# Attention denominators: pair sums in a buffer of their own, added up by accumulating transfers

**Profile.** One profiled execution on the slowest core, in us unless ns is written; L12 is line 12 of the kernel. 1 busy time (PEld: TensorE's weight loads), 2 busy tenths in 40 slices (PEclk: granted clock), 3 DMA queues, 4 the chain that ended last, 5 costly groups with the idle time before them and its releaser, 6 DMA issues. The chain is left out here.

```text
span 3105.5 us, 41981 instructions
## 1 busy us (share of the span) xinstructions
PE 2925.1 (94%) x13484; PEld 1817.4 (59%) x13484; DVE 2436.1 (78%) x3676; ACT 1722.1 (55%) x1852; POOL 1455.6 (47%) x822
## 2 busy tenths in 40 slices
PE   8999999999999998989998779999999999999996
PEld 6788777887787776668875434343433333333432
DVE  6888987888888877778987977786868787877821
ACT  5666676666775665666664024544444544544463
POOL 3455555555554433344633214444444445454564
PEclk9999999999999999999998679999999999999998
DMA  9999998999997886779986443332323324232220
GB/s 365 348 349 341 336 344 312 348 336 337 354 345 287 292 308 223 267 266 354 360 323 211 125 138 109 109 110 99 113 98 106 115 84 139 82 128 94 86 72 24
DMA packets 141213, 686.00 MB, mean 221 GB/s; under 512 B 14656, under 2 KB 20160, under 8 KB 75456
## 3 DMA queue, kind: packets, MB, share of 16 engines
q1 hardware_dynamic: 139296, 681.63, 61.5%
q10 hardware_dynamic: 1696, 1.58, 0.1%
HBM read 674.77 MB, written 2.10 MB: 218 GB/s over the span
## 5 line engine op out<-in xcount | busy, mean ns | idle before, releaser
L550 DVE TENSOR_TENSOR adj_lo<-raw,adj_hi 128x2048 fp32r<-128x2048 f32 x512 | 1205.3, 2376 | 242.4 <-ACT adj_hi L370 233.0
L370 ACT ACTIVATE adj_hi<-raw 128x2048 fp32r<-128x2048 f32 x512 | 978.6, 1916 | 493.8 <-DMA raw<-adj_t_dram 345.7
L932 POOL TENSOR_TENSOR E<-E 128x1024 f32<-128x1024 f32 x256 | 603.8, 2379 | 669.7 <-DVE mask_q L1220 555.1
L997 ACT ACTIVATE E<-psum 128x512 f32<-128x512 f32 x1024 | 577.4, 596 | 580.4 <-PE psum L1106 521.4
L1242 DVE CUSTOM_DVE_ANT_0 masked<-psum,mask_q 128x512 bf16<-128x512 f32 x896 | 578.6, 687 | 157.2 <-PE psum L1064 156.6
L450 PE MATMUL psum<-adj_hi,x_hi 128*128 128x512 f32 x2048 | 589.4, 410 | 39.7 <-POOL x_lo L333 21.9
L457 PE MATMUL psum<-adj_lo,x_hi 128*128 128x512 f32 x2048 | 556.7, 394 | 15.7 <-DVE adj_lo L550 15.2
L1106 PE MATMUL psum<-QB,K 98*128 98x512 f32 x1024 | 561.8, 584 | 0.0
L453 PE MATMUL psum<-adj_hi,x_lo 128*128 128x512 f32 x2048 | 558.1, 395 | 1.4 <-issue 1.4
L450 PEld LDWEIGHTS psum<-adj_hi,x_hi 128*128 128x128 f32 x2048 | 387.9, 192 | 150.2 <-issue 35.7
L457 PEld LDWEIGHTS psum<-adj_lo,x_hi 128*128 128x128 f32 x2048 | 386.3, 190 | 107.2 <-DVE adj_lo L550 26.4
(11 more groups left out here) (145 smaller groups left out, 1945.6 us busy)
## 6 DMA issues: line engine op xcount, KB each, us to landing
raw<-adj_t_dram SPq DMA_DIRECT2D x448, 1024.0 KB, 7.1
raw<-adj_dram SPq DMA_DIRECT2D x64, 1024.0 KB, 6.8
raw_q<-adj_dram SPq DMA_DIRECT2D x128, 512.0 KB, 4.5
raw_t<-adj_t_dram SPq DMA_DIRECT2D x128, 512.0 KB, 3.7
K<-E SPq DMA_DIRECT2D x96, 64.0 KB, 2.0
out_dram<-y SPq DMA_DIRECT2D x8, 256.0 KB, 2.5
w_sb<-weights_dram ACTq DMA_DIRECT2D x1, 960.0 KB, 8.5
X<-x_dram SPq DMA_DIRECT2D x1, 256.0 KB, 3.0
```

What stands on the lines that cost most here:

```text
L370: act.activation(adj_hi[:, slot, :], raw[:, slot, :], ACT.Copy, **sums)\
L550: nc.vector.tensor_tensor(adj_lo[:, slot, :], raw[:, slot, :], adj_hi[:, slot, :].bitcast(F32), ALU.subtract)\
L932: pool.tensor_tensor(E[:, q % 2, part_], E[:, q % 2, part_], E[:, 2 + q % 2, part_], ALU.add)\
L997: act.activation(E[:, exp_slot(t), h * CHUNK:(h + 1) * CHUNK], bank(h % 2), ACT.Exp)\
```

**Old kernel.**

| what | us |
|---|---|
| median of three runs (lowest, highest) | 3108.16 (3106.87, 3110.46) |
| the profiled execution | 3107.27 |
| its span in the profile | 3105.5 |
| TensorE matmuls busy | 2925.1 (94%) |
| VectorE busy | 2436.1 (78%) |
| ScalarE busy | 1722.1 (55%) |
| GpSimd busy | 1455.6 (47%) |
| accumulating matmuls with ones, first start to last start | 1855.3 to 3081.4 |

**Computes.**

```python
q, k, v = (x @ W + b).reshape(n, H, C)        # one each, H, C = 4, 32
attn = einsum('nhc,mhc->hnm', q, k) / sqrt(C)
neg = where(adj == 0, -inf, attn);  m = max(neg, axis=-1)
e = where(adj == 0, 0, exp(neg - m))
denom = sum(e, axis=-1)
out = einsum('hnm,mhc->hnc', e / where(denom == 0, 1, denom), v)
beta = sigmoid(concat([out, x_r, out - x_r]) @ Wb)   # x_r = x @ Ws + bs
return beta * x_r + (1 - beta) * out
```

**Patch.** GpSimd writes the sum of a pair into `E_pair`, the first pair of a chunk into `E_sum`. Pairs 1 to 14 are added to `E_sum` by a transfer that accumulates, issued by GpSimd, one for each half of 512 KB; the sum of the next pair waits until it has landed. Pair 15 stays in `E_pair`. TensorE multiplies both buffers with ones once a chunk, at t = 1 and t = 3 of the next chunk. The copy of the denominators, the division and what follows move by two tiles, the store by four. To make room, `denom` and `mixed` are kept in `beta`, and `masked` has two slots in place of four.

```diff
+        E_pair = sb("E_pair", [P, HEADS * CHUNK])
+        E_sum = sb("E_sum", [P, HEADS * CHUNK])
-        masked = sb("masked", [P, 4, CHUNK], BF16)
+        masked = sb("masked", [P, 2, CHUNK], BF16)
-        denom = sb("denom", [P, CHUNK])
-        mixed = sb("mixed", [P, CHUNK])
+        sum_in = [sem(f"sum_in{s}") for s in range(2)]
+        MOVED = PAIRS - 2
-        DIVIDE_AT, ..., NORM_AT = (4, 5, 6, 8), 9, 10, 12, 13, 14, 16
+        DIVIDE_AT, ..., NORM_AT = (6, 7, 8, 10), 11, 12, 14, 15, 16, 18
...
 # GpSimd, pair q, half hp
                             pool.wait_ge(exp_done, HEADS * (NT * c + 2 * q + 1) + 2 * hp + 2)
-                            pool.wait_ge(summed, NT * c + 2 * q + 1)
+                            if q == 0 and c > 0:
+                                pool.wait_ge(counted, 2 * (c - 1) + 1)
+                            elif q == 1 and c > 0:
+                                pool.wait_ge(counted, 2 * c)
+                            elif q > 1:
+                                pool.wait_ge(sum_in[hp], 16 * (MOVED * c + q - 1))
                             pool.wait_ge(mask_t_ready, min(PAIRS * c + q + 3, PAIRS * NC))
                             pool.wait_ge(mask_q_ready, min(4 * (QT * (c + 1) + 1) + q + 2, 4 * NT))
-                            pool.tensor_tensor(E[:, q % 2, part_], E[:, q % 2, part_], E[:, 2 + q % 2, part_], ALU.add)
+                            pool.tensor_tensor((E_pair if q else E_sum)[:, part_], E[:, q % 2, part_],
+                                               E[:, 2 + q % 2, part_], ALU.add).then_inc(pair_added, 1)
+                            if 1 <= q <= MOVED:
+                                pool.wait_ge(pair_added, 2 * (PAIRS * c + q) + hp + 1)
+                                pool.dma_start(E_sum[:, part_], E_pair[:, part_], accum_op=ALU.add)\
+                                    .then_inc(sum_in[hp], 16)
...
 # ScalarE, tile t: before it writes its slot of E
-                            if t % 2 == 0 and h == 0:
-                                at_least(act, counted, PAIRS * c + q - 1)
-                            if t % 2 == 1 and h == 0:
+                            if h == 0:
                                 at_least(act, summed, NT * c + t - 3)
-                            if t % 2 == 1 and h % 2 == 0:
+                            if h % 2 == 0:
                                 at_least(act, pair_added, 2 * (PAIRS * c + q - 2) + h // 2 + 1)
...
 # TensorE
-                def count_pair(c, q):
-                    pe.wait_ge(pair_added, 2 * (PAIRS * c + q + 1))
+                def count(c, part):
+                    if part == 0:
+                        for hp in range(2):
+                            pe.wait_ge(sum_in[hp], 16 * MOVED * (c + 1))
+                        at_least(pe, denoms_read, c)
+                    else:
+                        pe.wait_ge(pair_added, 2 * PAIRS * (c + 1))
                     for h in range(HEADS):
-                                              E[:, q % 2, h * CHUNK:(h + 1) * CHUNK],
-                                              start=(q == 0), stop=(q == PAIRS - 1))
+                        src = (E_sum, E_pair)[part][:, h * CHUNK:(h + 1) * CHUNK]
+                        mm = nc.tensor.matmul(bank(DEN_BANK)[h * C:(h + 1) * C, :], ones[:, :], src,
+                                              start=(part == 0), stop=(part == 1))
...
-                        if t % 2 == 1 and t > 1:
-                            count_pair(c, (t - 3) // 2)
-                        elif t == 1 and with_finish:
-                            count_pair(c - 1, PAIRS - 1)
+                        if t in (1, 3) and with_finish:
+                            count(c - 1, t // 2)
...
 # VectorE, side scores
-                        at_least(dve, side_read, number - 3)
+                        at_least(dve, side_read, number - 1)
-                            out=masked[:, j % 4, :], in0=src,
+                            out=masked[:, j % 2, :], in0=src,
```

More of the change, by code:

```diff
@@ L726, in graph_kernel @@
         PAIRS = NT // 2
+        MOVED = PAIRS - 2
         PREP = HEADS + QT * (HEADS * KC + 1) + 2
         FINISH = 2
-        DIVIDE_AT, LOGIT_AT, GATE_AT, MIX_AT, XR_AT, TURN_AT, NORM_AT = (4, 5, 6, 8), 9, 10, 12, 13, 14, 16
+        DIVIDE_AT, LOGIT_AT, GATE_AT, MIX_AT, XR_AT, TURN_AT, NORM_AT = (6, 7, 8, 10), 11, 12, 14, 15, 16, 18
         def bank(b):
@@ L843, in body @@
                             load_q(*quarter_of(c, t // 2))
-                        if with_finish and t == 16:
+                        if with_finish and t == 20:
                             store(c - 1)
@@ L927, in _ @@
                             pool.wait_ge(exp_done, HEADS * (NT * c + 2 * q + 1) + 2 * hp + 2)
-                            pool.wait_ge(summed, NT * c + 2 * q + 1)
+                            if q == 0 and c > 0:
[4 more added lines that the diff above has]
+                                pool.wait_ge(sum_in[hp], 16 * (MOVED * c + q - 1))
                             pool.wait_ge(mask_t_ready, min(PAIRS * c + q + 3, PAIRS * NC))
                             pool.wait_ge(mask_q_ready, min(4 * (QT * (c + 1) + 1) + q + 2, 4 * NT))
-                            pool.tensor_tensor(E[:, q % 2, part_], E[:, q % 2, part_], E[:, 2 + q % 2, part_], ALU.add)\
-                                .then_inc(pair_added, 1)
+                            pool.tensor_tensor((E_pair if q else E_sum)[:, part_], E[:, q % 2, part_],
[4 more added lines that the diff above has]
+                                    .then_inc(sum_in[hp], 16)
                 rsqrt(pool, LAST_NORMS + 2 + NC - 1, QT)
@@ L962, in copy_denominators @@
                 def copy_denominators(c):
-                    act.wait_ge(counted, PAIRS * (c + 1))
-                    act.activation(denom[:, :], bank(DEN_BANK), ACT.Copy).then_inc(denoms_read, 1)
+                    act.wait_ge(counted, 2 * (c + 1))
+                    at_least(act, y_ready, c)
+                    act.activation(beta[:, :], bank(DEN_BANK), ACT.Copy).then_inc(denoms_read, 1)
                 def gate(c, base):
@@ L984, in body @@
                             copy_sums(c - 1)
-                        if t == 2 and with_finish:
+                        if t == 4 and with_finish:
                             copy_denominators(c - 1)
@@ L1085, in side @@
                         for t in range(QT):
-                            mm = nc.tensor.transpose(dst[:, t * P:(t + 1) * P], mixed[:, t * P:(t + 1) * P],
+                            mm = nc.tensor.transpose(dst[:, t * P:(t + 1) * P], beta[:, t * P:(t + 1) * P],
                                                      ident[:, :])
@@ L1118, in sum_values @@
                     mm.then_inc(summed, 1)
-                def count_pair(c, q):
-                    pe.wait_ge(pair_added, 2 * (PAIRS * c + q + 1))
-                    if q == 0:
+                def count(c, part):
+                    if part == 0:
+                        for hp in range(2):
+                            pe.wait_ge(sum_in[hp], 16 * MOVED * (c + 1))
                         at_least(pe, denoms_read, c)
+                    else:
+                        pe.wait_ge(pair_added, 2 * PAIRS * (c + 1))
                     for h in range(HEADS):
-                        mm = nc.tensor.matmul(bank(DEN_BANK)[h * C:(h + 1) * C, :], ones[:, :],
-                                              E[:, q % 2, h * CHUNK:(h + 1) * CHUNK],
-                                              start=(q == 0), stop=(q == PAIRS - 1))
+                        src = (E_sum, E_pair)[part][:, h * CHUNK:(h + 1) * CHUNK]
+                        mm = nc.tensor.matmul(bank(DEN_BANK)[h * C:(h + 1) * C, :], ones[:, :], src,
+                                              start=(part == 0), stop=(part == 1))
                     mm.then_inc(counted, 1)
@@ L1172, in _ @@
                 sum_values(NC - 1, NT - 1)
-                count_pair(NC - 1, PAIRS - 1)
+                for part_ in range(2):
+                    count(NC - 1, part_)
                 base = side_base(NC - 1) + FINISH
@@ L1250, in side @@
                         dve.wait_ge(mask_q_ready, 2 * kc + t // 2 + 1)
-                        at_least(dve, side_read, number - 3)
+                        at_least(dve, side_read, number - 1)
                         at = ((kc % 2) * QT + t) * CHUNK
                         nc.vector.tensor_tensor_reduce(
-                            out=masked[:, j % 4, :], in0=src, in1=mask_q[:, 1, at:at + CHUNK], scale=1.0,
+                            out=masked[:, j % 2, :], in0=src, in1=mask_q[:, 1, at:at + CHUNK], scale=1.0,
                             scalar=FLOOR, op0=ALU.add, op1=ALU.max, accum_out=first_maxima[:, t, h, kc:kc + 1])\
@@ L1305, in divide @@
                         dve.wait_ge(denoms_read, c + 1)
-                        chain.link(nc.vector.scalar_tensor_tensor(denom[:, :], denom[:, :], 0.0, denom[:, :],
```

(7 more changed lines are left out.)

**Outcome.** Change in run time: -0.32%.

The changed kernel takes 3096.7 us (median of 18 runs, 3084.75 to 3105.17) against 3106.5 us before on the same chips: a ratio of 0.9968, 95% interval 0.9958 to 0.9977. It is faster by 0.3%, or 10 us, where 91 us (3108 to 3017) were forecast.

What follows compares the result with a forecast made beforehand. TensorE was taken to bound the attention stage. 3108 - 119 (count matmuls) - 14 (waits) + 12 (last chunk) + 20 (VectorE) + 10 (slipping loops) = 3017 us, range 2980 to 3170.

Steps and rivals of the forecast that it cites:

- slipping loops: Attention stage: 10 us added to the forecast time for loops of sum, issue and transfer that slip.
- 12 for the last chunk: Last chunk: TensorE busy only 111.74 us, pairs shorter, so the sum-and-transfer loop binds there; 12 us of gain taken back.
- TensorE sets the pace: Attention stage: TensorE busy 116.63 of 120 us; 7/8 of count matmuls go, 119.4 us, and up to 14 us of waits.
- A denser VectorE: Attention stage: VectorE, at up to 84% before, gets denser and turns gain into waits for side banks, 20 us more.
- the full 133: Gain from the removed count matmuls and their waits, all on the path setting the end: floor about 3108 - 133 = 2975 us.
- The ring of two masked rows: Masked rows with two slots: claimed to cost nothing that shows.
- A half's loop: Pair sums of a half: sum 2.38 us, issue, transfer, next sum take 8.1 to 9.1 us, just about a pair.
- Nothing for the load: GpSimd and DMA engines: 224 accumulating transfers of 512 KB are added there, with no term for their load in the sum.
- The strongest way to the slower side: Accumulating transfers at half rate or slower, landing after 8 us: loop 11.4 us, kernel about 3230 us; 0.27 for slower overall.

**Why the prediction missed: the transfer was priced at its usual time and its load at nothing.**

**The main cause.** The change removed the matmuls with ones as intended, but a pair sum on GpSimd could start only after the transfer of the sum before it in the same half had landed. With the transfers left out altogether the kernel took 2993.9 us (ratio to the kernel before 0.9656); the changed one has 0.9968. Of these 3.1%, some 97 us, of which the prediction had 22 (10 for slipping loops, 12 for the last chunk), half is the loop over the single buffer: with one more half buffer, and nothing left out, the kernel took 3039.6 us (0.9802), 1.66% or 51 us better. Another 1.1%, some 35 us (23 to 46 us by the intervals of the two runs), is load, the bytes and GpSimd's issuing: with as many transfers of the same size that no sum waited for and that hardly waited for each other, it still took 3026.3 us (0.9768). The small rest, 0.35%, is perhaps the transfers' waiting for each other, which is not shown.

Point by point:

- *TensorE sets the pace, and 119 us of matmuls and up to 14 us of waits go.* Right. The matmuls with ones fell from 136.5 to 18.8 us, and without the transfers 3.44% of the time went, 107 us.
- *A denser VectorE gives 20 us of it back.* About right. The kernel without transfers fell 26 us short of the full 133, and TensorE's idle time before side scores rose from 6.8 to 28.8 us there. The ring of two masked rows shows no cost, as forecast: VectorE's operation on them took 685 ns in the changed kernel and 687 before.
- *A half's loop is sum, issue, landing, 8.1 to 9.1 us, just about the pair of 8.7 us; 10 us for slipping loops.* **This is the step that failed.** Its typical value was about right: the landing was put at 4.7 to 5.7 us and 1 us for issuing, and the median is 5.2 us with the issuing (0.88 us) in it, which makes a loop of about 8 us. But where a loop is nearly as long as its slot, the spread decides, not the median. Landings went up to 8.8 us, and 35 of 224 took over 7.5 us; one of 8.12 us, with the DMA engines full for its second half, made the time from sum to sum 11.3 us. GpSimd waited 63 times, 131 us in all, ScalarE's waits for sums went from 46.7 to 135.1 us, and one more half buffer regained 51 us, where 10 had been put down. A transfer of a quarter of the size landed in 2.8 us, and the time fell to 3006.2 us (0.9703).
- *Nothing for the load.* The sum had no term for it, and it is worth about 35 us. The DMA engines went from 0.31 to 0.80 of their time in the seven full chunks, and the mask loads landed after 4.5 in place of 3.7 us. VectorE's mask operations took 34 us more than before (3 us more without the transfers), because some of them now fell into a pair sum of GpSimd. How much of the 35 us came through late masks and how much through these longer operations was not separated.
- *12 us back in the last chunk.* Right in kind, too small. Without transfers that chunk took 112.3 us, with them 137.0, which is 24.7 us more, where it took 124.5 before; and behind it TensorE was idle for 8.6 us until the last sum was made and its transfer had landed.
- *The slow clock was not thought of.* The same score, mask and value matmuls took 1280.1 us in place of 1236.2. The granted clock was 0.97 of full speed in the seven full chunks and 0.92 in the last, where it was 1.00 in both before; after one gap of 1.58 us it was 0.58 for 4 us. Such a wait cost more than its own length.
- *The strongest way to the slower side, 8 us to landing and a loop of 11.4 us,* was the right mechanism. It struck often enough to take much of the gain, but not in each pair. Its price was added up wrongly: fourteen loops of 11.4 us are 160 us, not 170, and against 154 us a chunk the same reckoning gives about 3155 us, not 3230.

An attempt to cut the loop by summing in place and letting the transfer read the slot of E took 3248.8 us (1.0481): ScalarE then waited 409.6 us for landings before it could write the slot again.

**What to carry to other kernels.**

Before a transfer is put into a loop of engines, take the loop at its slowest landings, with the other loads on the way, and not at the median, and compare it with the period that it must fit; if the two are near, give the buffer one more slot, even half a one. A landing that must be waited for belongs where the slot has been idle longest: half a buffer more on the sums was worth 51 us, while moving the wait to the slots of E cost 5.1%, some 159 us. Work taken off the pacing engine pays only as far as the next loop allows, and a short gap that a late loop leaves in TensorE can also cost clock.

**What the runs showed of the hardware.**

A transfer that accumulates between two places in SBUF takes more of the DMA engines than the plain loads from DRAM. The queues in the attention stage of the changed kernel (packets, MB, share of 16 engines):

```profile
q0 software_dynamic: 32256, 117.45, 48.1%
q1 hardware_dynamic: 53072, 122.17, 28.5%
```

That is 1.76 times the share for each MB, and its landing took 4.4 us at the least and 5.2 us in the median for 512 KB. Whether the adding or the places make the difference was not separated. The Trainium skill, "DMA: Bandwidth & Descriptors", section "Anatomy of one DMA — SWDGE (gpsimd) path", fits a transfer issued by GpSimd with 2.0 us plus its bytes over 436 GB/s; an estimate from that page is 3.2 us for 512 KB and 2.3 us for 128 KB. The runs show 5.2 and 2.8 us in the median, beside other transfers, and 4.4 and 2.6 us at the least: the measured slope is steeper for a transfer that accumulates between two places in SBUF, 1.8 us for the 384 KB between the two at the least, where the estimate has 0.9.

GpSimd's issuing took 0.88 us a transfer, for 512 KB and for 128 KB alike.

A pair sum on GpSimd stretches a mask operation of VectorE that begins during it. After, all 128 of the same shape, and one of them with the sum beside it (start, length):

```profile
L1228 DVE TENSOR_SCALAR mask_t<-raw_t x128: 684/693/2920, 1832.0 to 3044.9; 128x1024 bf16<-128x1024 f32 x128
...
2401.13 2.69 POOL L939 TENSOR_TENSOR E_pair<-E 128x1024 f32<-128x1024 f32 x1
2403.26 1.12 DVE L1228 TENSOR_SCALAR mask_t<-raw_t 128x1024 bf16<-128x1024 f32 x1
```

Before, the longest of them took 696 ns: GpSimd waited 555.1 us for masks before its sums, and so did not run beside them. After, 32 mask operations took over 0.8 us, and 31 of these ended 0.55 to 0.56 us after the end of a pair sum that they had begun in, whatever their length. It is not the issuing: the run that sums in place issues as many transfers, and its longest mask operation took 1.14 us. The Trainium skill, "SBUF — State Buffer", section "Who interferes with whom", says that such a VectorE operation can share a port pair with GpSimd, which whoever comes first holds for its whole instruction; the stretched operations agree with that, though no run here took the port away as the only change.
